# Attention and routed feed-forward on one core: the projection in another order on every engine

## The chip, the cores and the metric

The kernel runs on one core of a Trainium2 chip. The metric is the device time of one execution in microseconds. An engine is written as in the profile: PE (TensorE), PEld (its weight loads), DVE (VectorE), ACT (ScalarE), POOL (GpSimd), SP (SyncE, which issues most transfers).

## What is computed

x is 4 batches of 1024 rows of 128. The reference, cut to its core:

```python
q = (x @ Wq.T).reshape(B, S, H, hd)            # B, S, D = 4, 1024, 128; H = 16, hd = 8; the same for k, v
q = q * cos - jnp.roll(q, 1, axis=-1) * sin    # and k
scores = jnp.einsum('bhqd,bhkd->bhqk', q, k) / math.sqrt(hd)
ctx = jnp.einsum('bhqk,bhkd->bhqd', softmax(scores), v)
...
x = x + attn(layernorm(x))                     # ctx @ Wo.T
x = x + ffn(layernorm(x))                      # 8 experts (128 -> 512 -> 128, gelu), each row goes to its best one
```

## The kernel before

The program is four blocks, and all engines meet at a barrier between them: projection, attention, routing, experts.

**Projection** (`project_inputs`, L185) is the block that the change rewrites. It works batch by batch, each batch 1024 rows as 8 tiles of 128. For a batch: DVE takes mean and variance (`row_norms`, L153; bn_stats, bn_aggr, + eps at L170), ACT the square root (L339), DVE the reciprocal and one Newton step in four small operations (L175 to L181) and the eight normalized tiles `xn` (L306). PE transposes them (L372), ACT copies the result to `xn_t` (L345). PE multiplies `xn_t` with the weights of queries and keys (L379: two halves each, eight passes in all) and of the values (L385). DVE multiplies queries (t = 0) and keys (t = 1) with the rope table into `qk_rot` (L314). Each product is split into three bf16 pieces whose sum is the fp32 value: DVE casts the first (L318), POOL subtracts it (`qk_rest`, L281), ACT casts the rest into the second (L356), POOL subtracts again into the third (L285). ACT copies the values from PSUM into `v_stage` in eight parts (L353). SP stores the pieces to `q_parts` and `k_parts` (L253) and `v_stage` to `v_ones` (L257), all in HBM.

`qk_pieces` and `v_stage` are one buffer each: the first cast of the next batch waits for the stores of the pieces (`parts_out`), the value copies for the store of the values (`v_out`). `qk_rot` and `qk_rest` are single too: the next rope product waits for POOL's first subtractions (`rest_done`). The order on each engine is the order in which the code is written. On ACT, batch b is: xn_t, square root of b+1, values, second pieces. On DVE: norm b+1, rope and first piece of queries, rope and first piece of keys. After the stores of batches 0 and 1, SP issues the twelve loads of the first stacks of the attention (`load_max_stacks`, L130), each of which reads `q_parts` or `k_parts` several times over; then the stores of batches 2 and 3.

**Attention** (`attend`) goes through 16 groups of four heads. PE computes all maxima of group 0 first (L602), DVE reduces them (L540), and then scores (L621), exponents on ACT (L576) and the products with the values (L632) run with the maxima of the next group between them. Its SP list begins with a wait for all stores of the projection, then loads the stacks of the exponents.

**Routing** (`route`) handles eight halves of a batch: output projection, residual, `row_norms` once more (on 4 tiles, so its small operations have 4 columns), normalized rows (L842), expert scores, ranks, and indirect stores of the rows in the order of their experts. `NORM_STEPS` counts the semaphore steps of `row_norms` for both users.

## Time and profile before

| | us |
|---|---|
| runs of the kernel before: median (lowest to highest of 3) | 999.35 (998.83 to 1000.45) |
| the profiled execution: its time | 998.75 |
| its span, first to last instruction | 996.9 |
| mean granted clock of TensorE, share of full speed | 0.913 |
| busy: PE, DVE, ACT, POOL | 875.0, 773.6, 636.1, 153.3 |

The span lies 1.85 us within the profiled execution's time. In the page's 40 slices of 24.9 us each (tenths of busy time), the first three are the projection and the start of the attention:

```profile
PE   4634799999999999999999999999998777727996
DVE  6928799999999999999999999999990176653654
PEclk9775599999999999999999999999999767657998
DMA  4455141332414224142341423414233354226773
```

A busy share tells how much an engine does in a slice, not which engine the others wait for; that is read from the timeline and its waits. PEclk is the granted clock in tenths.

### The profile page before, as it was taken

The numbers are of one execution on the slowest core, as the hardware profiler recorded it, in microseconds if no ns is written. First come the engines' busy times: TensorE is split into PE (matmuls) and PEld (weight loads), VectorE is DVE, ScalarE is ACT, GpSimd is POOL, SyncE is SP. The second block draws the span as 40 slices with busy tenths as digits, with TensorE's granted clock in tenths as the row PEclk, the third lists the DMA queues.
The fourth block names the chain that finished last, engine by engine and source line by source line (L and its number), as shares of the span: only waits on it lengthen the run. The fifth ranks groups of instructions, "written<-read, shape, count | busy, mean of one in ns | idle before, by whom it ended". The sixth has DMA issues, their size and how long they took to land. (4 is left out here: it accounts for less than half of the span.)

```text
span 996.9 us, 19647 instructions
## 1 busy us (share of the span) xinstructions
PE 875.0 (88%) x5265; PEld 300.6 (30%) x5266; DVE 773.6 (78%) x1134; ACT 636.1 (64%) x1213; POOL 153.3 (15%) x274
## 2 busy tenths in 40 slices
PE   4634799999999999999999999999998777727996
PEld 2310121212222222222212222222221366617996
DVE  6928799999999999999999999999990176653654
ACT  2230388888888888888888888888888411103443
POOL 4551000000000000000000000000000033332554
PEclk9775599999999999999999999999999767657998
DMA  4455141332414224142341423414233354226773
GB/s 116 173 161 185 51 121 48 105 88 77 130 50 111 85 77 122 51 118 75 86 116 49 127 70 92 110 48 134 62 89 123 113 174 139 77 85 205 220 211 88
DMA packets 61142, 108.65 MB, mean 109 GB/s; under 512 B 20027, under 2 KB 35774, under 8 KB 54993
## 3 DMA queue, kind: packets, MB, share of 16 engines
q1 hardware_dynamic: 51952, 90.88, 32.1%
q10 hardware_dynamic: 6336, 11.01, 3.7%
q0 software_dynamic: 2816, 6.32, 1.8%
q8 instruction: 17, 0.28, 0.1%
q14 instruction: 21, 0.16, 0.1%
HBM read 82.86 MB, written 25.84 MB: 109 GB/s over the span
## 5 line engine op out<-in xcount | busy, mean ns | idle before, releaser
L540 DVE TENSOR_REDUCE neg_max<-m_ps 128x1 f32<-128x1024 f32 x512 | 601.7, 1219 | 60.4 <-PE m_ps L602 59.0
L576 ACT ACTIVATE probs<-s_ps 128x512 f32<-128x512 f32 x1024 | 553.9, 598 | 138.1 <-PE s_ps L621 133.0
L621 PE MATMUL s_ps<-exp_q,exp_k 75*128 75x512 bf16 x1024 | 311.7, 386 | 3.6 <-ACT probs L576 3.6
L632 PE MATMUL o_ps<-probs,v_sb 128*9 128x512 f32 x2048 | 268.6, 596 | 0.9 <-ACT probs L576 0.7
L602 PE MATMUL m_ps<-max_k,max_q 56*128 56x512 bf16 x1024 | 171.4, 399 | 29.8 <-DVE neg_max L540 16.4
L621 PEld LDWEIGHTS s_ps<-exp_q,exp_k 75*128 75x128 bf16 x1024 | 60.3, 97 | 291.5 <-ACT probs L576 289.3
L515 POOL TENSOR_TENSOR neg_pieces<-neg_t,zero_row 128x32 bf16<-128x32 f32 x32 | 8.0, 251 | 632.9 <-DVE neg_t L546 632.9
L602 PEld LDWEIGHTS m_ps<-max_k,max_q 56*128 56x128 bf16 x1024 | 48.8, 93 | 180.6 <-issue 114.5
L632 PEld LDWEIGHTS o_ps<-probs,v_sb 128*9 128x9 f32 x2048 | 30.5, 88 | 106.4 <-ACT probs L576 89.7
L1165 DVE TENSOR_TENSOR pre<-h_ps,b_sb 128x512 f32<-128x512 f32 x40 | 27.7, 692 | 40.1 <-PE h_ps L1227 34.6
L1245 PE MATMUL y_ps<-w_sb,hid 128*128 x320 | 45.4, 285 | 2.0 <-ACT hid L1210 1.0
L1227 PE MATMUL h_ps<-x_t,up 128*128 128x128 f32 x320 | 44.6, 284 | 1.8 <-ACT x_t L1203 1.8
L1148 POOL DMA_INDIRECT out<-final,row_in x40 | 39.9, 998 | 21.2 <-POOL gate_pool L1145 19.7
L1227 PEld LDWEIGHTS h_ps<-x_t,up 128*128 128x128 f32 x320 | 40.5, 199 | 2.7 <-ACT x_t L1203 2.5
L1245 PEld LDWEIGHTS y_ps<-w_sb,hid 128*128 128x128 f32 x320 | 39.5, 194 | 6.0 <-issue 5.2
L1203 ACT COPY x_t<-xt_ps 128x128 f32<-128x128 f32 x40 | 10.6, 265 | 47.0 <-PE xt_ps L1238 23.8
L1210 ACT ACTIVATE hid<-pre 128x512 f32<-128x512 f32 x40 | 25.2, 630 | 23.8 <-DVE pre L1165 21.0
L379 PE MATMUL qk_ps<-xn_t,wqk_sb 128*128 128x512 f32 x32 | 22.5, 866 | 19.2 <-ACT xn_t L345 19.2
L797 POOL DMA_INDIRECT sorted_rows<-rows,slot x32 | 31.2, 976 | 9.0 <-issue 8.1
L810 DVE CAST before_sb<-before_f 128x256 bf16<-128x256 f32 x1 | 0.3, 294 | 37.9 <-PEq L401 37.9
L973 PE MATMUL ct_ps<-ident_sb,raw 128*128 128x128 f32 x128 | 26.5, 394 | 3.6 <-DVE taken_bf L812 3.6
L353 ACT COPY v_stage<-v_ps 128x128 f32<-128x128 f32 x32 | 5.8, 306 | 33.7 <-DMA v_ones<-v_stage 28.3
(115 smaller groups left out, 439.7 us busy)
## 6 DMA issues: line engine op xcount, KB each, us to landing
max_q<-q_parts SPq DMA_DIRECT2D x68, 192.0 KB
max_k<-k_parts SPq DMA_DIRECT2D x68, 192.0 KB
up<-w ACTq DMA_DIRECT2D x40, 256.0 KB, 3.1
exp_q<-q_parts SPq DMA_DIRECT2D x48, 192.0 KB
exp_k<-k_parts SPq DMA_DIRECT2D x48, 192.0 KB
ctx_raw<-ctx_sb SPq DMA_DIRECT2D x32, 256.0 KB, 3.2
raw<-ctx_raw SPq DMA_DIRECT2D x8, 1024.0 KB, 5.9
row_in<-sorted_rows SPq DMA_DIRECT2D x40, 128.5 KB, 2.9
```

What stands on the lines that cost most here:

```text
L540: nc.vector.tensor_reduce(neg_max[:, hf, col:col + 1], m_ps[u % 2][:], mybir.AxisListType.XY, ALU.max, negate=True).then_inc(m_free, 1)
L576: nc.scalar.activation(probs[t % 2][:, j, :], s_ps[s_bank(par, n)][:], ACT.Exp, scale=QK_SCALE).then_inc(exp_done, 1)
L602: last = nc.tensor.matmul(m_ps[u % 2][:, kh, :], max_q[par][rows, j, qc * P:(qc + 1) * P], max_k[par][rows, j, kh * HALF:(kh + 1) * HALF], ...
L621: nc.tensor.matmul(s_ps[s_bank(par, n)][:], exp_k[par][0:SCORE_ROWS, j, kc * P:(kc + 1) * P], exp_q[par][0:SCORE_ROWS, j, hf * HALF:(hf + ...
L632: last = nc.tensor.matmul(o_ps[j * QUAD:j * QUAD + VW, :], v_sb[par][:, kc, j, :], probs[t % 2][:, j, :], start=(kc == 0), stop=(kc == TIL ...
L797: nc.gpsimd.indirect_dma_start(sorted_rows, bass.IndirectOffsetOnAxis(ap=slot[h][:, c:c + 1], axis=0), rows[h][:, c, :], None).then_inc(se ...
L973: last = nc.tensor.transpose(ct_ps[:, c * NG + g, :], raw[h][:, g, c * P:(c + 1) * P], ident_sb[:])
L1148: nc.gpsimd.indirect_dma_start(out, bass.IndirectOffsetOnAxis(ap=token, axis=0), final[p][:], None, bounds_check=B * S - 1, oob_is_err=Fal ...
L1165: nc.vector.tensor_tensor(pre[p % 2][:], h_ps[p % 2][:], b1_sb[:, bass.ds(e, 1), :].rearrange("p o c -> p (o c)").unsqueeze(2).to_broadcas ...
L1210: nc.scalar.activation(hid[p % 2][:], pre[p % 2][:], ACT.Gelu).then_inc(hid_ready, 1)
L1227: last = nc.tensor.matmul(h_ps[p % 2][:, f, :], up[p][:, f * P:(f + 1) * P], x_t[p][:], start=True, stop=True)
L1245: last = nc.tensor.matmul(y_ps[q % 2][:, 0:D], hid[q % 2][:, f, :], w2_sb[:, bass.ds(e, 1), f, :].rearrange("p o d -> p (o d)"), start=(f ...
```

## The change

1. `qk_pieces` becomes two buffers, used in turn, each with semaphores of its own. The first cast of batch b waits for the stores of batch b-2.
2. The first piece is cast by ACT (`first_piece`), not by DVE.
3. SP stores the values of a batch ahead of its pieces.
4. On PE the transposes of batch b+1 (`turn`) follow the values of batch b; the query and key products wait for their own rope product each.
5. On DVE a norm runs two batches ahead, behind the rope products of batch b, and waits for the transposes only ahead of its tiles.
6. On ACT: first piece of queries, values, xn_t of the next batch, first piece of keys, second piece of queries, square root of b+2, second piece of keys.
7. An activation on a constant (`root`) stands ahead of the first square root.
8. The Newton step takes three operations, not four, two of them with a scalar and two tensors (`scalar_tensor_tensor`); `row_norms` is used by the routing too.
9. The loops over batches are unrolled.

```diff
--- before.py
+++ after.py
...
             leaving = [of_attention.enter_context(nc.sbuf_tensor(name, shape, dt)) for name, shape, dt in
-                       (("qk_pieces", [P, PIECES, 2, S], BF16), ("v_stage", [P, NG, TILES, G * VW], F32))]
-            parts_out = [of_attention.enter_context(nc.semaphore(name)) for name in ("q_parts_out", "k_parts_out")]
+                       (("qk_pieces0", [P, PIECES, 2, S], BF16), ("qk_pieces1", [P, PIECES, 2, S], BF16), ("v_stage", [P, NG, TILES, G * VW], F32))]
+            parts_out = [of_attention.enter_context(nc.semaphore(name)) for name in ("q_parts_out0", "k_parts_out0", "q_parts_out1", "k_parts_out1")]
...
-NORM_STEPS = 7
+NORM_STEPS = 6
...
     dve.wait_ge(sqrt_done, turn + 1)
     dve.reciprocal(rstd, tmp).then_inc(step, 1)
     dve.wait_ge(step, count + 3)
-    dve.tensor_tensor(tmp, rstd, rstd, ALU.mult).then_inc(step, 1)
+    dve.scalar_tensor_tensor(tmp, rstd, -0.5, rstd, ALU.mult, ALU.mult).then_inc(step, 1)
     dve.wait_ge(step, count + 4)
     dve.tensor_tensor(tmp, tmp, mv[:, :, 1], ALU.mult).then_inc(step, 1)
     dve.wait_ge(step, count + 5)
-    dve.tensor_scalar(tmp, tmp, -0.5, 1.5, ALU.mult, ALU.add).then_inc(step, 1)
+    dve.scalar_tensor_tensor(rstd, tmp, 1.5, rstd, ALU.add, ALU.mult).then_inc(step, 1)
     dve.wait_ge(step, count + 6)
-    dve.tensor_tensor(rstd, rstd, tmp, ALU.mult).then_inc(step, 1)
-    dve.wait_ge(step, count + 7)
 
 
 def project_inputs(nc, x, wq_t, wk_t, wv_t, rope, ident, x_all, ident_sb, stacks, max_in0, leaving, parts_out, v_out,
...
-        qk_pieces, v_stage = leaving
+        qk_pieces, v_stage = leaving[0:2], leaving[2]
+        root = sb("root", [P, 1])
...
             def batch(b):
 
+                sp.wait_ge(v_copied, (b + 1) * TILES)
+                sp.dma_start(v_ones[b * NG:(b + 1) * NG].rearrange("g p f -> p g f"),
+                             v_stage[:].rearrange("p g c f -> p g (c f)")).then_inc(v_out, 16)
                 for t, parts in enumerate((q_parts, k_parts)):
                     sp.wait_ge(piece0_done, 2 * b + t + 1)
                     sp.wait_ge(piece1_done, 2 * b + t + 1)
                     sp.wait_ge(piece2_done, 2 * b + t + 1)
-                    sp.dma_start(parts[:, bass.ds(b * NG, NG)].rearrange("a g c j s -> (g c j) a s"),
-                                 qk_pieces[:, :, t, :]).then_inc(parts_out[t], PARTS)
-
-                sp.wait_ge(v_copied, (b + 1) * TILES)
-                sp.dma_start(v_ones[bass.ds(b * NG, NG)].rearrange("g p f -> p g f"),
-                             v_stage[:].rearrange("p g c f -> p g (c f)")).then_inc(v_out, 16)
+                    sp.dma_start(parts[:, b * NG:(b + 1) * NG].rearrange("a g c j s -> (g c j) a s"),
+                                 qk_pieces[b % 2][:, :, t, :]).then_inc(parts_out[2 * (b % 2) + t], PARTS)
 
             batch(0)
             batch(1)
...
-            with sp.Fori(2, B) as b:
+            for b in range(2, B):
                 batch(b)
 
         @block.gpsimd
...
             def batch(b):
+                pieces = qk_pieces[b % 2]
...
-                    nc.gpsimd.tensor_tensor(qk_rest[:, t, :], qk_rot[:, t, :], qk_pieces[:, 0, t, :],
+                    nc.gpsimd.tensor_tensor(qk_rest[:, t, :], qk_rot[:, t, :], pieces[:, 0, t, :],
                                             ALU.subtract).then_inc(rest_done, 1)
...
-                    nc.gpsimd.tensor_tensor(qk_pieces[:, 2, t, :], qk_rest[:, t, :], qk_pieces[:, 1, t, :],
+                    nc.gpsimd.tensor_tensor(pieces[:, 2, t, :], qk_rest[:, t, :], pieces[:, 1, t, :],
                                             ALU.subtract).then_inc(piece2_done, 1)
-
-
 
...
-            batch(0)
-            with pool.Fori(1, B) as b:
+            for b in range(B):
                 batch(b)
 
         @block.vector
         def _(dve):
             def norm(b):
 
-                dve.wait_ge(xt_done, b)
                 row_norms(nc.vector, norm_step, b * NORM_STEPS, var_ready, sqrt_done, b,
-                          x_all[:, bass.ds(b * TILES, TILES), :], stats, mv, rstd[:, :], norm_tmp[:, :], gate[:, :])
+                          x_all[:, b * TILES:(b + 1) * TILES, :], stats, mv, rstd[:, :], norm_tmp[:, :], gate[:, :])
+                if b > 0:
+                    dve.wait_ge(xt_done, b)
                 for c in range(TILES):
-                    nc.vector.tensor_scalar(xn[:, c, :], x_all[:, bass.ds(b * TILES + c, 1), :].rearrange("p o d -> p (o d)"),
+                    nc.vector.tensor_scalar(xn[:, c, :], x_all[:, b * TILES + c, :],
                                             mv[:, c, 0:1], rstd[:, c:c + 1], ALU.subtract, ALU.mult).then_inc(xn_ready, 1)
 
             def batch(b):
...
 
                     dve.wait_ge(rest_done, 2 * b)
                     nc.vector.tensor_tensor(qk_rot[:, t, :], qk_ps[:, t, :], rope_sb[:], ALU.mult).then_inc(rot_done, 1)
-                    dve.wait_ge(rot_done, 2 * b + t + 1)
-
-                    dve.wait_ge(parts_out[t], b * PARTS)
-                    nc.vector.tensor_copy(qk_pieces[:, 0, t, :], qk_rot[:, t, :]).then_inc(piece0_done, 1)
-
 
             dve.wait_ge(x_in[0], 16)
             norm(0)
...
             norm(1)
 
             dve.wait_ge(weights_in, 16 * 5)
-            batch(0)
-            with dve.Fori(1, B - 1) as b:
-                norm(b + 1)
+            for b in range(B):
                 batch(b)
-            batch(B - 1)
+                if b + 2 < B:
+                    norm(b + 2)
 
         @block.scalar
         def _(act):
...
                 act.wait_ge(var_ready, b + 1)
                 nc.scalar.activation(norm_tmp[:], mv[:, :, 1], ACT.Sqrt).then_inc(sqrt_done, 1)
 
-            def batch(b, last=False):
+            def turned(b):
                 act.wait_ge(xt_done, b + 1)
 
                 act.wait_ge(v_done, b)
                 nc.scalar.copy(xn_t[:], tp_ps[:]).then_inc(xt_copied, 1)
-                if not last:
-                    square_root(b + 1)
+
+            def values(b):
                 act.wait_ge(v_done, b + 1)
 
                 act.wait_ge(v_out, b * 16)
                 for c in range(TILES):
                     dst = v_stage[:, :, c, :].rearrange("p g (j w) -> p g j w", w=VW)[:, :, :, 0:HD]
                     nc.scalar.copy(dst, v_ps[:, c, :].rearrange("p (g j w) -> p g j w", g=NG, w=HD)).then_inc(v_copied, 1)
-                for t in range(2):
-                    act.wait_ge(rest_done, 2 * b + t + 1)
-                    nc.scalar.copy(qk_pieces[:, 1, t, :], qk_rest[:, t, :]).then_inc(piece1_done, 1)
-
+
+            def first_piece(b, t):
+                act.wait_ge(rot_done, 2 * b + t + 1)
+                if b >= 2:
+
+                    act.wait_ge(parts_out[2 * (b % 2) + t], b // 2 * PARTS)
+                nc.scalar.copy(qk_pieces[b % 2][:, 0, t, :], qk_rot[:, t, :]).then_inc(piece0_done, 1)
+
+            def second_piece(b, t):
+                act.wait_ge(rest_done, 2 * b + t + 1)
+                nc.scalar.copy(qk_pieces[b % 2][:, 1, t, :], qk_rest[:, t, :]).then_inc(piece1_done, 1)
+
+            nc.scalar.activation(root[:], v_stage[:, 0, 0, HD:VW], ACT.Sqrt)
             square_root(0)
-            batch(0)
-            with act.Fori(1, B - 1) as b:
-                batch(b)
-            batch(B - 1, last=True)
+            turned(0)
+            square_root(1)
+            for b in range(B):
+                first_piece(b, 0)
+                if b + 1 < B:
+                    values(b)
+                    turned(b + 1)
+                first_piece(b, 1)
+                if b + 1 == B:
+                    values(b)
+                second_piece(b, 0)
+                if b + 2 < B:
+                    square_root(b + 2)
+                second_piece(b, 1)
 
         @block.tensor
         def _(pe):
             pe.wait_ge(weights_in, 16 * 5)
-            def batch(b):
-
-                pe.wait_ge(xt_copied, b)
+            def turn(b):
+                if b > 0:
+                    pe.wait_ge(xt_copied, b)
                 for c in range(TILES):
                     pe.wait_ge(xn_ready, TILES * b + c + 1)
                     last = nc.tensor.transpose(tp_ps[:, c * P:(c + 1) * P], xn[:, c, :], ident_sb[:])
                 last.then_inc(xt_done, 1)
+
+            def queries_keys(b):
                 pe.wait_ge(xt_copied, b + 1)
-
-                pe.wait_ge(rot_done, 2 * b)
                 for t, done in enumerate((q_done, k_done)):
+                    if b > 0:
+
+                        pe.wait_ge(rot_done, 2 * (b - 1) + t + 1)
                     for h in range(2):
                         last = nc.tensor.matmul(qk_ps[:, t, h * HALF:(h + 1) * HALF], wqk_sb[:, t, :],
                                                 xn_t[:, h * HALF:(h + 1) * HALF], start=True, stop=True)
                     last.then_inc(done, 1)
 
-                pe.wait_ge(v_copied, b * TILES)
+            def values(b):
+                if b > 0:
+                    pe.wait_ge(v_copied, b * TILES)
                 for c in range(TILES):
                     last = nc.tensor.matmul(v_ps[:, c, :], xn_t[:, c * P:(c + 1) * P], wv_sb[:], start=True, stop=True)
                 last.then_inc(v_done, 1)
 
-            batch(0)
-            with pe.Fori(1, B) as b:
-                batch(b)
+            turn(0)
+            for b in range(B):
+                queries_keys(b)
+                values(b)
+                if b + 1 < B:
+                    turn(b + 1)
 
 
 def attend(nc, max_q, max_k, exp_q, exp_k, v_sb, max_in, exp_in, parts_out, v_out, q_parts, k_parts, v_ones, shift_rows,
...
         def _(sp):
 
             for out in parts_out:
-                sp.wait_ge(out, PARTS * B)
+                sp.wait_ge(out, PARTS * B // 2)
             sp.wait_ge(v_out, 16 * B)
             load_exp_stacks(sp, q_parts, k_parts, 0, exp_q[0], exp_k[0], exp_in[0])
             sp.dma_start(v_sb[0][:].rearrange("p c j w -> p (c j w)"), v_ones[0]).then_inc(exp_in[0], VLOAD)
```

ACT, from the program's start through batch 0: before (`v_stage` is the value buffer, L339 the square root),

```order
L339 ACT_TABLE_LOAD
L339 ACTIVATE norm_tmp<-mv 128x8
L345 COPY xn_t<-tp_ps 128x1024
L339 ACTIVATE norm_tmp<-mv 128x8
L353 COPY v_stage<-v_ps 128x4x4x8 x8
L356 CAST qk_pieces<-qk_rest 128x1024 x2
```

and now, through batch 0 (L330 is the square root, L336 the copy of the turned x, L351 the first piece, L344 the values, L355 the second piece):

```order
L357 ACT_TABLE_LOAD
L357 ACTIVATE root<-v_stage 128x1
L330 ACTIVATE norm_tmp<-mv 128x8
L336 COPY xn_t<-tp_ps 128x1024
L330 ACTIVATE norm_tmp<-mv 128x8
L351 CAST qk_pieces0<-qk_rot 128x1024
L344 COPY v_stage<-v_ps 128x4x4x8 x8
L336 COPY xn_t<-tp_ps 128x1024
L351 CAST qk_pieces0<-qk_rot 128x1024
L355 CAST qk_pieces0<-qk_rest 128x1024
L330 ACTIVATE norm_tmp<-mv 128x8
L355 CAST qk_pieces0<-qk_rest 128x1024
```

The first pieces and the next batch's turned x have moved in between, and the table load waits for nothing.

SP around the loads of the first stacks: before, the stores of batch 1, the first loads, and behind all twelve the loop over batches 2 and 3,

```order
L253 DMA q_parts<-qk_pieces 128x3x1024
L253 DMA k_parts<-qk_pieces 128x3x1024
L257 DMA v_ones<-v_stage 128x4x288
L141 DMA max_q0<-q_parts 24x1x4096
L147 DMA max_k0<-k_parts 24x1x4096
...
L253 DMA q_parts<-qk_pieces 128x3x1024
L250 REGISTER_ALU
L253 DMA k_parts<-qk_pieces 128x3x1024
L256 ISA
L257 ISA
L257 DMA v_ones<-v_stage 128x4x288
```

and now:

```order
L249 DMA v_ones<-v_stage 128x4x288
L255 DMA q_parts<-qk_pieces1 128x3x1024
L255 DMA k_parts<-qk_pieces1 128x3x1024
L141 DMA max_q0<-q_parts 24x1x4096
L147 DMA max_k0<-k_parts 24x1x4096
...
L249 DMA v_ones<-v_stage 128x4x288
L255 DMA q_parts<-qk_pieces0 128x3x1024
L255 DMA k_parts<-qk_pieces0 128x3x1024
```

The store of the values stands ahead of the pieces, on both sides of the loads.

## Rows read from the trace of the kernel before

**Rows 1.** Stretches of the span: engines busy (instructions), PEclk, DMA share, GB/s

```profile
core 0: us, PE busy (x) PEld busy (x) DVE busy (x) ACT busy (x) POOL busy (x), PEclk, DMA share, GB/s
0.00:78.00 78.00, 34.42 (x128) 20.44 (x129) 47.71 (x145) 19.73 (x50) 41.21 (x23) 0.81 0.49 156
78.00:787.00 709.00, 684.59 (x4096) 139.58 (x4096) 607.84 (x546) 566.98 (x1057) 31.88 (x130) 0.97 0.33 90
787.00:896.00 109.00, 71.10 (x361) 60.81 (x361) 67.02 (x323) 12.29 (x25) 32.81 (x41) 0.63 0.42 132
```

**Rows 2.** Timeline, last batch to barrier: start, length, engine, line, what [idle before <-releaser]

```profile
72.29 4.20 POOL L285 TENSOR_TENSOR qk_pieces<-qk_rest,qk_pieces 128x1024 bf16<-128x1024 f32 x2 [0.24 <-ACT qk_pieces L356]
...
77.28 0.37 SPq L257 DMA_DIRECT2D v_ones<-v_stage  x1
78.10 0.13 POOL L525 MEMSET zero_row<- 128x32 f32 x1 [1.61 <-POOLq L188]
```

**Rows 3.** Timeline, PE: the attention's first scores

```profile
113.70 0.13 PEld L621 LDWEIGHTS s_ps<-exp_q,exp_k 75*128 75x128 bf16 x2 [0.44 <-issue]
```

**Rows 4.** Timeline, 45 to 72 us: SP's queue (issue times) and the waits on its stores

```profile
45.77 1.05 SPq L141 DMA_DIRECT2D max_q<-q_parts  x1
...
53.97 0.29 SPq L141 DMA_DIRECT2D max_k<-k_parts  x1
...
59.36 0.38 SPq L257 DMA_DIRECT2D v_ones<-v_stage  x1
...
66.41 0.69 DVE L318 CAST qk_pieces<-qk_rot 128x1024 bf16<-128x1024 f32 x1 [4.89 <-DMA q_parts<-qk_pieces]
...
69.83 1.45 ACT L353 COPY v_stage<-v_ps 128x128 f32<-128x128 f32 x8 [13.48 <-DMA v_ones<-v_stage]
```

**Rows 5.** Timeline, 6 to 20 us: norms of batches 0 and 1, first rope product

```profile
6.92 1.29 DVE L170 TENSOR_SCALAR mv<-mv 128x8 f32<-128x8 f32 x1
8.29 1.28 ACT L339 ACT_TABLE_LOAD   x1 [8.15 <-DVE mv L170]
...
13.71 0.06 DVE L160 MEMSET gate<- 128x1 f32 x1 [0.69 <-PE tp_ps L372]
...
19.62 1.22 DVE L314 TENSOR_TENSOR qk_rot<-qk_ps,rope_sb 128x1024 f32<-128x1024 f32 x1
```

**Rows 6.** Timeline, 21 to 34 us: one cycle on ACT, then on DVE

```profile
21.90 1.45 ACT L353 COPY v_stage<-v_ps 128x128 f32<-128x128 f32 x8 [5.42 <-PE v_ps L385]
...
26.62 1.04 ACT L356 CAST qk_pieces<-qk_rest 128x1024 bf16<-128x1024 f32 x1 [1.71 <-POOL qk_rest L281]
27.57 1.00 ACT L345 COPY xn_t<-tp_ps 128x1024 f32<-128x1024 f32 x1
...
26.67 2.03 DVE L170 TENSOR_SCALAR mv<-mv 128x8 f32<-128x8 f32 x1
...
29.21 1.56 DVE L175 TENSOR_TENSOR norm_tmp<-rstd 128x8 f32<-128x8 f32 x1
...
31.42 1.88 DVE L306 TENSOR_SCALAR xn<-x_all,mv,rstd 128x128 f32 x7
...
33.47 1.22 DVE L314 TENSOR_TENSOR qk_rot<-qk_ps,rope_sb 128x1024 f32<-128x1024 f32 x1
```

**Rows 7.** Timeline, DVE in the routing: the last two steps of a norm

```profile
799.53 0.17 DVE L179 TENSOR_SCALAR norm_tmp<-norm_tmp 128x4 f32<-128x4 f32 x1
799.74 0.16 DVE L181 TENSOR_TENSOR rstd<-rstd,norm_tmp 128x4 f32<-128x4 f32 x1
```

**Rows 8.** Two stretches of 1 us, columns as in rows 1

```profile
12.00:13.00 1.00, 1.00 (x6) 0.73 (x4) 1.00 (x4) 0.00 (x0) 0.00 (x0) 1.00 0.18 49
...
69.00:70.00 1.00, 0.00 (x0) 0.00 (x0) 0.86 (x1) 0.17 (x2) 0.37 (x2) 0.69 0.08 28
```

**Rows 9.** Timeline, PE: queries and keys of batch 3

```profile
56.48 6.70 PE L379 MATMUL qk_ps<-xn_t,wqk_sb 128*128 128x512 f32 x8 [6.11 <-ACT xn_t L345]
```

**Rows 10.** Issues by line: engine, op, count, KB each, median us from issue to landing

```profile
q_parts<-qk_pieces SPq DMA_DIRECT2D x4, 768.0 KB, 3.5
...
v_ones<-v_stage SPq DMA_DIRECT2D x4, 576.0 KB, 5.1
```

## The prediction

> **What bounds the kernel now.** I read the busy time by stage first [rows 1]. Of 996.9 us the projection takes 78, the attention 709, the routing 109. In the attention TensorE is busy for 684.6 of 709 us; the change does not touch it. So the change is worth as much as it moves two things: the moment at which the attention starts, and the eight norms of the routing.
>
> The timeline, engine by engine, then says what sets that moment. All engines meet at a barrier that opens at 78.10 [rows 2]; the attention's first matmuls follow at once, and its first scores come straight behind the last maximum matmul (0.44 us of issue, no transfer waited for) [rows 3]. Its start moves rigidly with the barrier. Read backwards, the barrier waits for SP's last store (77.28), that for POOL's last pair of subtractions (72.29 to 76.49), that for ScalarE's value copies of batch 3 at 69.83, and these for a transfer: the store of batch 2's values out of the one value buffer, issued at 59.36 [rows 2, 4]. The first end (rot 0) is set by VectorE: its norm of batch 1 starts at 13.71 when the transposes release it [rows 5]. I write rot b for the moment at which VectorE starts batch b's first rope product: rot 0 is 19.62, rot 1 33.47 [rows 5, 6], and rot 2 the same 13.9 later.
>
> **The change part by part.**
>
> *Start.* ScalarE's table load (1.28 us at 8.29) stood behind the first variance [rows 5]; an activation on a constant now pulls it ahead. One of four small norm steps goes too, 0.21 us from start to start [rows 7]. So VectorE could begin norm 1 by about 11.5, and the transposes no longer hold it; what is left is the wait for all of x. The DMA share of 12 to 13 us is 0.18, so x's transfers end near 12.2; the values' transfer ended near 69.1 and its wait ended at 69.83, so a landing is seen 0.75 us after the last byte [rows 4, 8]. Norm 1 starts at 12.95, 0.76 sooner, and rot 0 comes at 19.62 - 0.76 - 0.21 = 18.65. The table load buys almost nothing here: x is late next.
>
> The Trainium skill (ScalarE: Activation LUTs, What ACT_TABLE_LOAD costs) puts a switch at about 2.66 us, drain included. The row has 1.28 us and the square root right behind it; with 2.66 the first tiles would be 1.4 us earlier still, and the sum the same, as x holds norm 1.
>
> *One cycle with a norm (rot b to rot b+1, b = 0 and 1).* ScalarE gets both first-piece casts. A cast of 128x1024 there is 1.04 us [rows 6]; VectorE's was 0.69 alone [rows 4]. Its order is now: cast 0, eight value copies (1.45), the copy of the turned x (1.00), cast 1 [rows 6]. POOL's second subtraction waits for all of them. From rot b: rope product 1.22, cast 1.05, values 1.47, turned 1.02, cast 1.05, 0.15 to POOL: 5.95. POOL then runs three subtractions back to back, 2.1 us each (4.20 for two) [rows 2]: it ends at +12.3.
>
> Meanwhile VectorE runs norm b+2. While POOL subtracts, a small operation with inputs in SBUF doesn't get through: L170 took 2.03 us and ended as POOL's instruction did, L175 1.56 us; alone they are 0.17 [rows 6, 7]. Norm b+2's square root stands behind ScalarE's second-piece cast (at +6.9 to +7.1). The three steps behind it find POOL busy: the first slips in at +8.1, the second at +10.2, the third at +12.3. Then eight tiles of 2.14 us [rows 6] (1.88 for seven) and rot b+1. A cycle is 12.3 + 0.1 + 2.1 = 14.5 us, against 13.87. So rot 1 is 18.65 + 14.5 = 33.15 and rot 2 is 47.7: the half microsecond per cycle eats the start's gain. If VectorE lost every boundary, the chain would run behind POOL, 0.6 later; if it never waited, see the second rival.
>
> TensorE isn't late in these cycles: x is turned at about +4.8, and the eight passes for queries and keys take 6.7 us where nearly all run at the low clock [rows 9], so both are there by +11.5.
>
> *Batches 2 and 3.* No norm stands between rot 2 and rot 3, and with two piece buffers rot 3's pieces wait for no store: in the trace a cast waited until 66.41 for batch 2's q store [rows 4]. rot 3 comes at about 56.1 (turned x at 52.6, half of the slow projection), POOL subtracts without a gap from 53.8 on, and its batch 3 could end at rot 2 + 20.7 = 68.4.
>
> *The value store in SP's queue.* This decides. Values of batch 3 are copied into the same single buffer, and ScalarE's second pieces stand behind them. Batch 2's store is now ahead of batch 2's pieces, but behind the twelve stack loads, which SP takes 8.5 us to issue (45.77 to 54.26) [rows 4]. Those start behind batch 1's k store: 33.2 + 12.3 = 45.5, then 46.1. So the value store is issued at 54.65, not 59.36. When does it land? By its duration in the trace, 10.5 us [rows 4], at 65.1. By the order of bytes: q (768 KB) landed at 66.4 and v (576 KB) at 69.8, with k (768 KB) and v between [rows 4, 10]: 2.5 us for 1,000 KB. q's own share is then 1.95 us, so the loads left the engines at 66.4 - 0.75 - 1.95 = 63.7. They start about 1 us sooner now, since batch 1's values were stored long before: 62.6, plus 1.5 for v and 0.75: 64.8. I take 64.8. Bounds: 59.8 if the loads hold nothing up (5.1 us is the median of the four value stores [rows 10]), 69.8 if nothing is gained.
>
> From there: values 1.45, cast 1.05, two subtractions 4.2 with their hand-overs end at +6.9; SP's k store and the barrier 0.95 more (no value store of 0.65 behind it now: from POOL's end to the barrier was 1.6 [rows 2]). Barrier at 64.8 + 7.85 = 72.65, against 78.10: **5.45 us** gained.
>
> *Routing.* row_norms is shared. There the norm lies on the loop of each of eight halves (scores wait for the normalized rows, the next residual for the scores' ranks), so each saves 0.20 us: the step at L179 starts 0.21 before L181 [rows 7]. **1.6 us.** The two new operations with a scalar and two tensors aren't in the trace. Bounds: 0.16, as the other four-column steps [rows 7], and 0.33, as the two that one of them replaces, which would take 16 x 0.17 = 2.7 back. I take 0.17.
>
> *At nothing:* the unrolled loops (branches stand where the engines wait for POOL anyway; without that cover they are a row or two less per batch, not more), the k store's landing (issued at 71.7, landing within 4 us, while the exponents' stacks are needed 35 us behind the barrier [rows 2, 3]).
>
> Sum: 5.45 + 1.6 = 7.05 us off the profiled execution's 998.75: 991.7. The median of the runs shown is 0.6 above that execution, so I give 992.0. Runs of before spread over 1.6 us; about 2 us (0.2%) can be told from nothing.
>
> **Rivals.**
>
> 1. *The value store doesn't hold batch 3.* If it lands by 61.7, POOL is the bound: barrier at 47.7 + 21.7 = 69.4, gain 8.7 + 1.6, time about 988.5. For it: the store is issued 4.7 us earlier, and the median one takes 5.1 us [rows 10]. Against: v took 10.5 us in the trace behind the same loads.
>
> 2. *The small steps slip through.* If the second and third step get in behind the first before POOL's next instruction takes hold, the tiles end at about +10.8, not +14.5. Two cycles would give 7 us, but cycle 1 is then held by TensorE and ScalarE, the loads come about 3 us earlier and the value store with them, near 61.6; barrier about 69.4 again, time about 988.5; with rival 1 on top, about 985. For it: L170 did get in between two subtractions. Against: L175 did not, though POOL's instruction had been running 0.6 us only. The Trainium skill (SBUF — State Buffer, SBUF: two separate sides) says that whichever starts first keeps the shared pair for its whole instruction, and the other blocks fully; by that rule this rival falls, and the trace's L175 agrees.
>
> 3. *It doesn't do what it says:* the store lands at 69.8 as before because the loads, not its place, decide. Barrier at 77.65, gain 0.5 + 1.6: 996.7. Little speaks for it, since its issue and what precedes it both move.
>
> 4. *Slower:* the same value copies, now in front of batch 3's second pieces with nothing else left to overlap. If the store, squeezed right behind the loads on engines that carry them, takes more than 19 us instead of 10.5 (landing past 73.9), the barrier comes past 81.7; at 75.5 it is 83.4, and the time 998.75 + 5.3 - 1.6 = 1002.4. From 73.9 on it is over 0.2% slower. Against: nothing in the trace takes so long.
>
> **How the numbers follow.** Forecast (a landing between 63 and 68, 989.5 to 995) 0.55; rivals 1 and 2 (985 to 989.5) 0.27; rival 3 and half-gains (995 to 999) 0.13; slower 0.05. The predicted time is the forecast's, 992.0. The range 985.5 to 996.5 leaves out the slower case, most of rival 3 and the combination of 1 and 2. Of the 0.13, some 0.04 is still over 2 us faster: faster 0.86, within 0.2% 0.09, slower 0.05.
>
> **What would show it.** Right: the table load before 3 us; rot 0 near 18.7, rot 1 near 33.2, rot 2 near 47.7; L175 to L179 ending as POOL's subtractions do; ScalarE idle before batch 3's value copies until about 65, released by the value store; barrier near 72.7; attention as long as before, 709 us; 0.2 us less in each of eight norms. Wrong: POOL without a gap to its last subtraction (rival 1), tiles beside POOL's subtractions (rival 2), a barrier past 77, or an attention of another length, which nothing here foresees.

## The result and the profile after

The changed kernel takes 1005.51 us (median of 13 runs, 1003.08 to 1016.03) against 1001.12 (13 runs of the kernel before, 998.83 to 1004.22): ratio 1.0058, 95% interval 1.0033 to 1.0082. It is slower by 0.6%, where 992.0 and a range of 985.5 to 996.5 were predicted. The profiled execution took 1008.12 us with a span of 1006.3, 9.4 longer than before.

By stages of the span, columns as in [rows 1]:

```profile
0.00:72.00 72.00, 35.61 (x128) 20.76 (x129) 40.28 (x133) 27.29 (x59) 41.20 (x23) 0.81 0.54 174
72.00:799.00 727.00, 694.30 (x4096) 139.42 (x4096) 607.67 (x546) 566.58 (x1057) 31.91 (x129) 0.96 0.32 88
799.00:909.00 110.00, 68.55 (x361) 58.84 (x361) 65.53 (x315) 12.31 (x25) 32.99 (x42) 0.64 0.42 131
```

The projection is 6 us shorter, as meant. The attention, whose code the change does not touch, is 18 us longer, with the same 4096 matmuls. From barrier to routing it took 708.9 us (78.10 to 786.96) and takes 727.5 (72.08 to 799.54).

The projection first. The timeline of ScalarE's start, of VectorE's first rope products, of the last batch on ScalarE and POOL, and of SP's queue (the answers to [rows 5, 6, 4, 2]):

```profile
0.72 1.28 ACT L357 ACT_TABLE_LOAD   x1 [0.59 <-PEq L1324]
...
12.98 0.06 DVE L160 MEMSET gate<- 128x1 f32 x1 [1.52 <-DMA x_all<-x]
...
18.69 2.35 DVE L311 TENSOR_TENSOR qk_rot<-qk_ps,rope_sb 128x1024 f32<-128x1024 f32 x2
...
25.53 0.91 DVE L175 SCALAR_TENSOR_TENSOR norm_tmp<-rstd 128x8 f32<-128x8 f32 x1
26.48 2.06 DVE L177 TENSOR_TENSOR norm_tmp<-norm_tmp,mv 128x8 f32<-128x8 f32 x1
28.57 2.04 DVE L179 SCALAR_TENSOR_TENSOR rstd<-norm_tmp,rstd 128x8 f32<-128x8 f32 x1
...
64.56 1.45 ACT L344 COPY v_stage<-v_ps 128x128 f32<-128x128 f32 x8 [5.25 <-DMA v_ones<-v_stage]
...
67.02 4.20 POOL L284 TENSOR_TENSOR qk_pieces<-qk_rest,qk_pieces 128x1024 bf16<-128x1024 f32 x2 [4.12 <-ACT qk_pieces L355]
...
71.31 0.37 SPq L255 DMA_DIRECT2D k_parts<-qk_pieces  x1
...
72.08 0.13 POOL L543 MEMSET zero_row<- 128x32 f32 x1 [0.86 <-POOLq L186]
```

Each moment lies within 1.6 us of its forecast; the barrier opens at 72.08, with 72.65 predicted. The first scores follow 35.6 us behind it in both kernels (113.70 and 107.70).

Now the attention. The page's table of DMA queues has a row for fetched instructions, q14, with 21 packets and 0.16 MB before. After:

```profile
q14 instruction: 50, 0.41, 0.1%
q8 instruction: 17, 0.28, 0.1%
```

Between 250 and 740 us, inside the attention, the kernel before has no packet of q14; the changed one has 27, of 8 KB (0.22 MB by 27). What goes with them is on ScalarE's timeline, where a pass of the loop over pairs begins (iterations 2 * pair + 1 and + 2, seven passes):

```profile
238.66 0.60 ACT L594 ACTIVATE probs<-s_ps 128x512 f32<-128x512 f32 x1 [0.43 <-PE s_ps L639]
241.64 2.06 ACT L594 ACTIVATE probs<-s_ps 128x512 f32<-128x512 f32 x4 [2.39 <-PE o_ps L650]
243.57 0.62 ACT L584 COPY ctx_sb<-o_ps 128x512 f32<-128x512 f32 x1
```

The copy at 243.57 is that of the iteration before, which stands behind the first step of a new pass. So the 2.39 us of idle time in front of 241.64 lie exactly at the branch back to the loop's start. The releaser named, a matmul, is not the cause. In the kernel before the same place has no gap:

```profile
243.05 0.60 ACT L576 ACTIVATE probs<-s_ps 128x512 f32<-128x512 f32 x1 [0.43 <-PE s_ps L621]
243.54 0.58 ACT L566 COPY ctx_sb<-o_ps 128x512 f32<-128x512 f32 x1
```

In the sequencer's own records the branch is taken at 238.73 and the next instruction of ScalarE starts at 241.45; in the kernel before 0.2 us lie between the two.

From one iteration's last store (L485 before, L503 after) to the next, the kernel before takes 41.9 us in the loop (42.1 in its first iteration). The changed one takes 43.5 to 43.9 in the six iterations that have the branch back in them. TensorE goes idle for 1.1 to 1.5 us in each stall. Behind two of the six its clock then falls from 2.4 to 1.2 GHz (0.50) for some microseconds; why behind these two stays open:

```profile
240.00:244.00 4.00, 2.50 (x14) 0.33 (x6) 1.80 (x3) 2.36 (x5) 0.00 (x0) 0.88 0.01 2
244.00:248.00 4.00, 4.00 (x20) 0.60 (x18) 2.67 (x4) 2.65 (x6) 0.99 (x4) 0.69 0.17 66
248.00:252.00 4.00, 4.00 (x27) 0.75 (x26) 3.77 (x4) 3.45 (x7) 0.00 (x0) 1.00 0.08 11
...
504.00:508.00 4.00, 4.00 (x16) 0.40 (x14) 2.36 (x2) 2.17 (x4) 0.85 (x4) 0.50 0.07 6
```

The bill of the 18.6 us: 14.6 between the first and the last of these stores (638.74 us against 624.17), of which the six iterations with a branch back are 10.3 (261.7 less six times 41.9) and the two behind them with the low clock 4.2 (43.13 and 44.84, each less 41.9); and 4.0 ahead of the first store, where TensorE stayed at 1.2 GHz for some 16 us behind the first scores, and for 7 us before.

**Theories.** The q14 packets show code fetched in blocks of 8 KB. A: ScalarE's loop code is fetched again in each pass, because 18 instructions more ahead of it moved it across the edge of a block. B: TensorE's clock suffers from the earlier start. C: the new order of pieces and values disturbs the attention's loads. Counted in the built program (two waits share an instruction), ScalarE's loop has 298 instructions and begins at place 147 before, at 165 after.

### The profile page after: what moved, and what is told of

Its sections match the earlier page's. It is cut to its first block and busy times, and to the rows that moved or that the text cites. A ratio compares the mean times of both kernels' runs of the same rounds, so it can differ in the third digit from the quotient of the medians.

```text
span 1006.3 us, 19509 instructions
## 1 busy us (share of the span) xinstructions
PE 883.3 (88%) x5265; PEld 298.9 (30%) x5266; DVE 764.5 (76%) x1114; ACT 643.3 (64%) x1222; POOL 153.4 (15%) x274
## 5 line engine op out<-in xcount | busy, mean ns | idle before, releaser
L558 DVE TENSOR_REDUCE neg_max<-m_ps 128x1 f32<-128x1024 f32 x512 | 601.5, 1219 | 79.1 <-PE m_ps L620 78.8
L639 PE MATMUL s_ps<-exp_q,exp_k 75*128 75x512 bf16 x1024 | 316.1, 390 | 11.1 <-ACT probs L594 10.5
L650 PE MATMUL o_ps<-probs,v_sb 128*9 128x512 f32 x2048 | 272.3, 604 | 1.4 <-ACT probs L594 0.7
L620 PEld LDWEIGHTS m_ps<-max_k,max_q 56*128 56x128 bf16 x1024 | 47.7, 93 | 180.4 <-issue 111.4
L1256 PE MATMUL xt_ps<-ident_sb,row_in 128*128 128x128 f32 x40 | 11.5, 287 | 16.8 <-DMA row_in<-sorted_rows 16.8
```

Source lines behind the costliest of these rows:

```text
L558: nc.vector.tensor_reduce(neg_max[:, hf, col:col + 1], m_ps[u % 2][:], mybir.AxisListType.XY, ALU.max, negate=True).then_inc(m_free, 1)
L620: last = nc.tensor.matmul(m_ps[u % 2][:, kh, :], max_q[par][rows, j, qc * P:(qc + 1) * P], max_k[par][rows, j, kh * HALF:(kh + 1) * HALF], ...
L639: nc.tensor.matmul(s_ps[s_bank(par, n)][:], exp_k[par][0:SCORE_ROWS, j, kc * P:(kc + 1) * P], exp_q[par][0:SCORE_ROWS, j, hf * HALF:(hf + ...
L650: last = nc.tensor.matmul(o_ps[j * QUAD:j * QUAD + VW, :], v_sb[par][:, kc, j, :], probs[t % 2][:, j, :], start=(kc == 0), stop=(kc == TIL ...
```

## The experiments

**after_pad60.** The changed kernel, and in `attend`, on ScalarE:

```
             act.sem_inc(ctx_out[1], 16)
+            for _ in range(120):
+                act.wait_ge(ctx_out[1], 16)
```

> The changed kernel, with 60 instructions that only wait for something long true added on ScalarE at the start of the attention, where it stands idle for 35 us. Theory A (place of the code): in the changed kernel ScalarE's attention loop of 298 instructions begins 18 instructions later in its stream (165 against 147 in the program) and no longer fits in the blocks that it holds, so that it is fetched again in each of the 7 passes, which the trace shows as instruction packets of 8 KB and a ScalarE stall of 2.1 to 2.4 us per pass. 60 more instructions move the loop to where it should fit again: no instruction packets between 250 and 740 us, attention back to 709 us from 727, the run at about 989 to 993 us, 0.99 of the kernel before. Theory B (clock): TensorE's clock falls behind because the attention starts 6 us earlier after another pattern of work; the padding leaves attention at 727 us and the run at 1.005 of before. Theory C (pieces and values in another order disturb the loads of the attention): also 727 us.

993.08 us, ratio 0.99 (0.9865 to 0.9934). No packet of q14 between 250 and 740 us, 42.0 us for each plain iteration, attention 711.6 us. That is 2.7 us more than before and than expected: 1.3 ahead of the first store, and 1.4 from iterations of 42.0 us instead of 41.9. The page's row is back to that of before:

```profile
q14 instruction: 21, 0.17, 0.1%
```

B and C fall as causes of the long iterations: start, order and loads are those of the changed kernel.

**before_pad18.** The same two lines with 36 waits, in the kernel before.

> The kernel before, with 18 instructions that only wait for something long true added on ScalarE at the start of the attention: its loop then begins at 165, as in the changed kernel, and nothing else differs. Theory A: instruction packets in each of the 7 passes, about 37 between 60 and 800 us as in the changed kernel, a ScalarE stall of about 2 us per pass, attention 722 to 728 us against 709, the run at 1.013 to 1.019 of the kernel before. Theories B and C: nothing changes, 1.000.

1014.92 us, ratio 1.0156 (1.0101 to 1.0211): 18 instructions that do nothing, where ScalarE stands idle for 35 us, cost 1.6%. The page and the timeline at the branch:

```profile
q14 instruction: 51, 0.41, 0.1%
```

```profile
241.65 0.60 ACT L576 ACTIVATE probs<-s_ps 128x512 f32<-128x512 f32 x1 [0.43 <-PE s_ps L623]
244.58 2.06 ACT L576 ACTIVATE probs<-s_ps 128x512 f32<-128x512 f32 x4 [2.34 <-PE o_ps L634]
246.51 0.62 ACT L566 COPY ctx_sb<-o_ps 128x512 f32<-128x512 f32 x1
```

The profiled attention took 719.5 us, a little under the range expected: the six iterations with a branch took 43.4 to 43.7, and the clock did not fall once.

**after_pad128** (256 waits), **after_pad20** (40) and **after_pad45** (90), each in the changed kernel, tell the blocks' size.

> As after_pad60 with 128 instructions instead of 60. Tells the size of a block under theory A: the packets are of 8 KB, which is 128 instructions of 64 bytes. If the blocks are of 128 instructions, this loop lies as badly as in the changed kernel (298 instructions over four blocks where three would do): 727 us of attention and 37 instruction packets. If they are of 256 instructions, it lies well (two blocks): 709 us and none between 250 and 740 us. The Trainium skill, page Runtime & NRT, section Instruction fetch mechanics, states blocks of 256 instructions and two of them held at a time on all engines but TensorE; by it this run has 709 us.

> The changed kernel with 20 waiting instructions on ScalarE, its attention loop at 185. So far: starts 147, 153 and 225 are fetched once, 165 and 293 in every pass. 298 instructions cover three blocks of 128 if the loop begins in the first 87 places of a block and four otherwise, a stretch of 41 places; with one edge between 153 and 165 the other lies between 194 and 206. So 185 is expected to be fetched in every pass (27 packets between 250 and 740 us, every other iteration 43.5 us) and the run near the changed kernel's time.

> The changed kernel with 45 waiting instructions on ScalarE, its attention loop at 210, beyond the far edge by the same count: no packets between 250 and 740 us, all iterations at 42.0 us, the run at 990 to 996 us.

after_pad128: 1007.72 us, ratio 1.006 (1.0031 to 1.0089), 27 packets between 250 and 740, attention 730.4 us. after_pad20: one run of 1004.23 us, 26 packets, attention 725.4. after_pad45: one run of 993.33 us, no packet, all iterations 42.0. Together with the others:

| loop begins at | kernels | packets between 250 and 740 us |
|---|---|---|
| 147, 153 | before; before_unrolled | no packet |
| 165 | after; before_pad18 | 27 |
| 185 | after_pad20 | 26 |
| 210, 225 | after_pad45; after_pad60 and six others | no packet |
| 293 (165 + 128) | after_pad128 | 27 |

This fits a period of 128 instructions: after_pad128 lies just 128 behind the changed kernel, and as badly. In it the loop is fetched once where it covers three blocks and in every pass where it covers four. (The starts alone would fit a period of 64 too; the packets of 8 KB speak for 128.) The edges lie between 153 and 165 and between 185 and 210; counting gave 41 bad places and an upper edge in 194 to 206, but neither edge was pinned down further. The Trainium skill (Runtime: NRT & Kernel Launch, Instruction fetch mechanics) puts 256 instructions in 16 KiB, so that a packet of 8 KB is 128 of them. This section (the expectation of after_pad128 names its page otherwise) also says that a taken branch to a page outside the held window waits for its fetch, and the trace agrees: ScalarE's 2.39 us of idle time stand at the branch. And it gives pages of 256 instructions, two of them held; by that after_pad128 would have lain well (two pages) and been as fast as after_pad60. It was not, so the measurement decides: 128.

**before_unrolled.** The kernel before with `Fori` replaced by `for` in the projection, on five engines.

> The kernel before with its projection loops written out on all five engines and nothing else changed; the step that the prediction had at nothing. ScalarE's attention loop then begins at instruction 153 of its stream in the program (147 before, 165 in the changed kernel). Theory A (place of the code, blocks of 128 instructions, as after_pad128 showed): all depends on whether 6 instructions are enough to bring the loop over the edge that lies between 147 and 165. If they are: instruction packets in all 7 passes and 1.010 to 1.018 of the kernel before. If they aren't: 0.998 to 1.002 and no packets between 250 and 740 us, so that the change's other 12 instructions on ScalarE (the first pieces with their waits) carried the loop over. Rival: writing the loops out costs by itself, by code fetched ahead of the barrier: barrier later than 78.1 us by over 1 us and no packets in the passes.

999.95 us, ratio 0.9996 (0.9981 to 1.001); barrier at 78.02, no packets between 250 and 740 us. Its loop begins at 153. So unrolling by itself does cost nothing, and its 6 places are not enough; with the other 12 on ScalarE (first pieces and their waits, the early activation) the loop lies over the edge. Whether those 12 alone, a start at 159, would have done it was not run.

The next four keep the attention loop at 225 and take back one part each; the trace shows the barrier, which is 71.8 us in after_pad60.

**v_late**: in SP's `batch`, the value store behind the loop over `t`.

> after_pad60 with SP's value store behind the two piece stores of its batch, as in the kernel before, everything else as changed. Tests whether the order of the stores earned part of the gain. Prediction's way: without the early value store the value buffer is released later for batches 1 to 3 and the last value store leaves last, at about 71.5 us behind the k pieces, so that the barrier opens at about 77 instead of 72.1 us and the run is 4 to 6 us longer than after_pad60 (0.5%). Rival: the two piece buffers alone bring the gain, barrier within 1 us of 72.1.

1001.0 us, ratio 0.9987 (0.9969 to 1.0006): barrier at 79.1, 7.3 us later, and the run 7.9 us longer than after_pad60, both more than expected. ScalarE's last value copies:

```profile
70.99 1.45 ACT L344 COPY v_stage<-v_ps 128x128 f32<-128x128 f32 x8 [9.27 <-DMA v_ones<-v_stage]
```

**one_buffer**: `qk_pieces[0]` for `qk_pieces[b % 2]`, and in `first_piece`

```
-                if b >= 2:
-                    act.wait_ge(parts_out[2 * (b % 2) + t], b // 2 * PARTS)
+                if b >= 1:
+                    act.wait_ge(parts_out[2 * ((b - 1) % 2) + t], ((b - 1) // 2 + 1) * PARTS)
```

> The changed kernel with the attention loop placed as in after_pad60 (225), and one piece buffer instead of two: each first piece waits for the stores of the batch ahead. By the trace of after_pad60 the stores of batches 0 and 1 have landed (28.73 and 42.70 us, 3.5 us each) when the next batch's first piece comes (34.09 and 48.07), so that only batch 3 waits: its first piece at 56.51 us would wait for a store issued at 56.68 us that lands 3.5 to 9.3 us later. Prediction's way: barrier 3 to 6 us later than 71.8, the run 3 to 6 us longer than after_pad60. Rival: the second piece of batch 3 waits for the values anyway until 65.5 us, which hides the wait: barrier within 1 us.

999.13 us, ratio 0.9965 (0.994 to 0.9989): barrier at 77.1, 5.3 us later. Batch 3's first piece waits for the store of batch 2's:

```profile
66.75 1.04 ACT L351 CAST qk_pieces<-qk_rot 128x1024 bf16<-128x1024 f32 x1 [10.69 <-DMA q_parts<-qk_pieces]
```

The late value store undoes all of the gain at the barrier and the single buffer most of it: two waits for landings run side by side, and the barrier comes with the later one.

**cast_dve**: `first_piece` taken out of ScalarE, and behind VectorE's rope product

```
+                    dve.wait_ge(rot_done, 2 * b + t + 1)
+                    if b >= 2:
+                        dve.wait_ge(parts_out[2 * (b % 2) + t], b // 2 * PARTS)
+                    nc.vector.tensor_copy(qk_pieces[b % 2][:, 0, t, :], qk_rot[:, t, :]).then_inc(piece0_done, 1)
```

> The changed kernel with the loop placed at 225 and the first piece cast by VectorE again, right behind its multiplication. Prediction's way: VectorE carries two casts more per batch on the chain from one batch to the next, so that the cycle of 14.0 us between first multiplications grows by 1 to 2.3 us, the third one comes at 48.7 to 51.3 instead of 46.8 us and the barrier 2 to 5 us later. Rival: the steps of the norm wait for POOL's subtractions anyway and the cycle stays within 0.3 us of 14.0.

993.92 us, ratio 0.9933 (0.991 to 0.9957). The rival's number was right: the third rope product came at 47.0 us, cycle 14.0; the barrier at 72.7, 1.0 later. Its way was another: with the casts in front, the three small steps got through in 0.17 us each, and the step at L170 (2.05 us) and the eight tiles (3.95 us, against 2.14) ran beside POOL's subtractions instead.

**seven_steps**: the four small steps of the norm as before.

> The changed kernel with the loop placed at 225 and the seven-step norm of the kernel before, in the projection and in routing. Prediction's way: one small step more in each of the two cycles that bind, 0.2 us if VectorE has the port to itself and 2.05 us if it stands beside POOL's subtraction: barrier 0.4 to 4.1 us later; routing 8 times 0.2 us = 1.6 us longer. Rival: routing differs from run to run by more than that (109.2 to 113.4 us in six traces so far), and nothing is to be seen there.

995.12 us, ratio 0.9941 (0.9917 to 0.9965): barrier at 72.4, 0.6 later, the low end, since the added step comes when POOL's third subtraction is over:

```profile
43.20 2.06 DVE L179 TENSOR_SCALAR norm_tmp<-norm_tmp 128x8 f32<-128x8 f32 x1
45.29 0.17 DVE L181 TENSOR_TENSOR rstd<-rstd,norm_tmp 128x8 f32<-128x8 f32 x1
```

Its routing took 113.3 us, measured from the end of the attention to the first read of a sorted row. The four traces with the seven-step norm have 111.9 to 113.4 (mean 112.9), the ten with the new one 107.9 to 113.3 (mean 110.2). The difference has the forecast's sign and is no smaller than its 1.6 us, but the spread within the ten is 5.4 us, so its size is not shown.

**two_values**: a second value buffer, `v_stage[b % 2]` with a semaphore of its own, `values` waiting only from batch 2 on. **two_values_root** also moves `square_root(b + 2)` ahead of `second_piece(b, 0)`.

> A version meant to beat both: the changed kernel with the loop placed at 225 and a second value buffer. In after_pad60 ScalarE waits until 64.2 us for the third value store to land before it copies the last values, though its last first piece ends at 60.4 us. With its own buffer the last batch's values go at 60.4 us, its second pieces at 62, its k pieces are stored at 67.5 to 68.5 instead of 71.0 us, and the barrier opens 2.5 to 3.8 us earlier than 71.8: the run at 988 to 991.5 us. Rival: the last value store then queues behind the third on the DMA rings and lands last, at 72 us or later, and the barrier doesn't move.

> two_values with the square root of the batch after next ahead of the second pieces on ScalarE. VectorE's reciprocal waits for it for 1.77 us per cycle; it would come 0.9 to 1.1 us earlier, so the third first multiplication at 45 to 46 instead of 46.8 us and the barrier 0.5 to 2 us ahead of two_values. Rival: the norm's three steps then stand earlier beside POOL's subtractions, each paying up to 2.05 us, and the cycle stays at 14.0 us.

two_values: 991.81 us, ratio 0.9873 (0.9845 to 0.9902), just above the 988 to 991.5 expected and the fastest here; its interval overlaps that of after_pad60, so only its lead over before and after is shown. POOL's last subtractions run without a gap, and the barrier opens 3.0 us earlier, at 68.7:

```profile
59.51 4.20 POOL L281 TENSOR_TENSOR qk_rest<-qk_rot,qk_pieces 128x1024 f32<-128x1024 f32 x2
63.67 4.20 POOL L285 TENSOR_TENSOR qk_pieces<-qk_rest,qk_pieces 128x1024 bf16<-128x1024 f32 x2
68.73 0.13 POOL L546 MEMSET zero_row<- 128x32 f32 x1 [0.86 <-POOLq L186]
```

two_values_root: 993.19 us, ratio 0.9898 (0.9881 to 0.9914); barrier at 68.6, 0.2 earlier than two_values. The rival was right: the reciprocal came 1.1 us earlier (38.98 against 40.10), and the step behind it took 1.85 us instead of 0.90.

## Why the prediction was wrong

**What held.** *Start:* table load at 0.72 (before 3), norm 1 at 12.98 (12.95), rot 0 at 18.69 (18.65). *Cycle:* 14.0 us, not 14.5: the three small steps were through 7.8, 9.9 and 11.9 us behind rot 0, each about 0.35 sooner than the +8.1, +10.2 and +12.3 assumed, and the tiles followed at once; so rot 1 at 32.71 (33.15), rot 2 at 46.69 (47.7) and rot 3 at 55.11 (56.1). *Value store:* issued at 53.09 (54.65), seen landed at 64.56 (64.8): 11.5 us, where 54.65 and 64.8 give 10.15. It left 1.6 us sooner and took 1.3 longer than forecast, so that the landing was met to 0.2 us partly by luck. *Barrier:* 72.08 (72.65), a gain of 6.0 us against 5.45. v_late and one_buffer show that it hangs on both the store's place and the second piece buffer, as argued. *Rivals:* 1 and 3 did not happen, as the store held batch 3 and landed 5.3 us earlier; 2 did not, as L177 and L179 each took a whole subtraction; nor 4.

*Routing:* the new operations took 0.16 each ("I take 0.17"):

```profile
810.79 0.16 DVE L175 SCALAR_TENSOR_TENSOR norm_tmp<-rstd 128x4 f32<-128x4 f32 x1
810.99 0.16 DVE L177 TENSOR_TENSOR norm_tmp<-norm_tmp,mv 128x4 f32<-128x4 f32 x1
811.18 0.16 DVE L179 SCALAR_TENSOR_TENSOR rstd<-norm_tmp,rstd 128x4 f32<-128x4 f32 x1
```

In this stage the changed kernel was 2.7 us faster in the profiled executions (109.2 against 111.9), of which eight steps of 0.20 would be 1.6.

*Sum:* 991.7 and the 0.6 between the median and the profiled execution make 992.3, not the 992.0 given; nothing hangs on it.

**What failed** is two sentences. "In the attention TensorE is busy for 684.6 of 709 us; the change does not touch it", and, under *At nothing*, the unrolled loops. Every edit was priced by the time of its instructions, and none by the place that they take. The projection's code stands ahead of the attention's in the same stream, and an edit there moves all that follows. Unrolling is free by itself, as before_unrolled shows, but it makes 6 of the 18 places. The sum should have had a term of its own: six branches back at 1.6 to 2.0 us, 10.3 in the profiled execution, and 4.2 of low clock behind two of them. (The 4.0 ahead of the first store is not of that term: see the last section.) after_pad60 is the changed kernel with this term taken away: 993.08 us, inside the predicted range. That it lies so near 992.0 is partly luck: its profiled execution (994.66) gained 4.1 us on that of before and not 7.05, namely 6.3 at the barrier, less 2.7 in the attention, and 0.5 behind it instead of 1.6. The slower side carried 0.05, all of it on rival 4, a mechanism in the projection; a rival "the attention loop's code no longer stays in place" was missing, though q14's silence between 250 and 740 us in the profile before showed that the loop was being held, and the count of instructions was to be had.

## What to carry to other kernels

Count the instructions ahead of every long loop, engine by engine, before and after an edit, and compare the rows of instruction packets inside the loop: more of them mean that it may cover one more block than it did. If so, filler waits on that engine where it idles move it back, here worth 12 us. And when an edit makes an untouched stage slower, look at that stage's regular period first: here one iteration in two was long, always at the branch back, and that pointed at the code and not at the data.

## What the runs showed of the hardware

- ScalarE's loop of 298 instructions is kept over its passes where it covers three blocks of 8 KB, and fetched again where it covers four, at five packets of 8 KB a pass. The engine then stalls for 2.1 to 2.4 us at the branch back, of which 1.5 to 2.0 reach the end of the iteration.
- TensorE's granted clock rose from 1.2 to 2.4 GHz between 115 and 126 us in all 14 traces, whether the first scores came at 104 or at 115. An attention without refetches took 708.9 us with 7 us at the low clock behind the first scores (before), 712.0 with 12 (cast_dve), 715.7 with 17 (two_values), and 717.2 with 20 (two_values_root). In the profiled executions two_values gave its 3.0 us of earlier barrier back in a longer attention (715.7 against 711.6 in after_pad60), and its span is only 1.5 us shorter. What sets the moment of the rise stays open: no run tried it. The stretch in two_values, columns as in [rows 1]:

```profile
104.00:120.00 16.00, 14.80 (x49) 1.86 (x47) 6.92 (x7) 9.16 (x16) 0.99 (x4) 0.50 0.26 65
120.00:124.00 4.00, 4.00 (x24) 0.63 (x20) 2.17 (x2) 2.30 (x5) 0.00 (x0) 0.80 0.49 154
```

- Also open: a plain iteration takes 42.0 us in after_pad60, v_late and one_buffer, and 41.9 in the kernel before, before_unrolled, cast_dve and seven_steps. These four have more instructions of VectorE ahead of the attention than the others; no run tried whether that is why.
